# The place of one activation in VectorE's order, in two attention phases of a graph network

## What was changed

In VectorE's list of stages for the first two attention phases, `elu`, the activation of the home rows, stood last in a place, behind the stages of the dense rows (`A.vector`). Now it stands ahead of them. Each stage keeps its offset, its waits and its instructions; the lists of the other engines stay as they are.

```diff
                 if n < 2:
                     prime(v, s_w)
                     weave(v, [(difference, 0, 1, 0, U, 0), (weigh, 2, 1, 0, U, 0), (walk, 2, 1, 0, U, 1), (join, 2, 1, 0, U, 0),
-                              *A.vector(v, step, FIRST, GROUPS - FIRST, 0, BESIDE), (elu, 3, 1, 0, U, 0)], step,
+                              (elu, 3, 1, 0, U, 0), *A.vector(v, step, FIRST, GROUPS - FIRST, 0, BESIDE)], step,
                           tail=[(U + 3, extra), (U + 4, lambda: join(XI, XK, 1)), (U + 5, lambda: elu(XI, XK, 1))])
```

## The computation

```python
def _gat(x, src, dst, W, a_src, a_dst, b, concat):
    h = (x @ W).reshape(n, h_, c_)
    e = (h * a_src).sum(-1)[src] + (h * a_dst).sum(-1)[dst]
    e = jnp.where(e > 0, e, 0.2 * e)
    ...
    alpha = w / (denom[dst] + 1e-16)
    out = jax.ops.segment_sum(h[src] * alpha[:, :, None], dst, num_segments=n)
    out = out.reshape(n, h_ * c_) if concat else out.mean(axis=1)
    return out + b
...
h = jax.nn.elu(_gat(x, src, dst, W1, as1, ad1, b1, True) + x @ s1W + s1b)
h = jax.nn.elu(_gat(h, src, dst, W2, as2, ad2, b2, True) + h @ s2W + s2b)
h = jax.nn.elu(_gat(h, src, dst, W3, as3, ad3, b3, False) + h @ s3W + s3b)
```

## The kernel as it stood

| | before |
|---|---|
| median of 3 runs | 6268.81 us (6266.82 to 6270.44) |
| profiled execution | 6273.94 us, span 6272.1 us |
| TensorE (PE) busy | 4199.7 us, 67% of the span |
| VectorE (DVE) busy | 3988.8 us, 64% |
| ScalarE (ACT) busy | 3484.7 us, 56% |
| GpSimd (POOL) busy | 3922.6 us, 63% |
| DMA | 1248.42 MB, mean 199 GB/s |

### Profiler output for the unedited kernel

One profiled execution on the slowest core, in us unless ns is written; L12 is line 12 of the kernel. 1 busy time (PEld: TensorE's weight loads), 2 busy tenths in 40 slices (PEclk: granted clock), 3 DMA queues, 4 the chain that ended last, 5 costly groups with the idle time before them and its releaser, 6 DMA issues. The chain is left out here.

```text
span 6272.1 us, 88302 instructions
## 1 busy us (share of the span) xinstructions
PE 4199.7 (67%) x20807; PEld 3080.5 (49%) x20840; DVE 3988.8 (64%) x13563; ACT 3484.7 (56%) x8858; POOL 3922.6 (63%) x4450
## 2 busy tenths in 40 slices
PE   1333339997436666799979699976488860088885
PEld 0111124554225555677758588855477750044443
DVE  4444446666758888666643566654678760387776
ACT  0111114445868888788856355546466650088887
POOL 2777767773566666355547466657266657577776
PEclk8555559998557777899989899987699985599998
DMA  5222227644867777699979699976499970144443
GB/s 211 63 63 63 63 67 124 129 132 146 286 200 207 223 222 222 225 332 337 338 261 323 212 357 359 353 234 195 144 317 330 322 249 5 21 135 132 132 132 96
DMA packets 796519, 1248.42 MB, mean 199 GB/s; under 512 B 257432, under 2 KB 401572, under 8 KB 794344
## 3 DMA queue, kind: packets, MB, share of 16 engines
q1 hardware_dynamic: 669832, 1027.99, 49.5%
q0 software_dynamic: 126176, 214.79, 13.4%
HBM read 581.00 MB, written 669.13 MB: 199 GB/s over the span
## 5 line engine op out<-in xcount | busy, mean ns | idle before, releaser
L442 POOL DMA_INDIRECT g_got<-rows,srcb x588 | 575.0, 978 | 558.2 <-DVE g_diff L2135 410.4
L442 POOL DMA_INDIRECT g_seen<-sd,srcb x588 | 566.5, 963 | 248.6 <-issue 191.1
L442 POOL DMA_INDIRECT g_got<-rows,hidx x588 | 589.3, 1002 | 179.2 <-issue 178.9
L2306 PE MATMUL g_pY<-g3w,g_dT 128*128 128x512 f32 (+1 forms) x1568 | 558.8, 512 | 1.2 <-ACT g_heads L2365 1.1
L442 POOL DMA_INDIRECT l_got<-x,edge_idx x393 | 372.7, 948 | 208.6 <-DVE l_bu L1368 103.1
L442 POOL DMA_INDIRECT e_xs<-in_x,e_slot x392 | 384.0, 980 | 119.3 <-issue 119.3
L610 PE MATMUL e_psT<-ident,e_acc 128*128 128x128 f32 x196 | 93.3, 476 | 521.9 <-DVE e_acc L563 521.9
L637 ACT ACTIVATE e_attv<-e_logit,batt 128x1 f32<-128x1 f32 x196 | 57.7, 294 | 672.8 <-DVE e_logit L550 672.8
L2306 PEld LDWEIGHTS g_pY<-g3w,g_dT 128*128 128x128 f32 x1568 | 306.4, 201 | 228.5 <-issue 212.3
L1520 PE MATMUL g_bank<-g2d,g_hx 128*128 128x264 f32 x1568 | 406.3, 389 | 0.0
L2365 ACT ACTIVATE g_heads<-g_pY,g_s 128x128 f32<-128x128 f32 x1176 | 320.2, 392 | 109.8 <-PE g_pY L2306 109.5
(11 more groups left out here) (516 smaller groups left out, 14631.1 us busy)
## 6 DMA issues: line engine op xcount, KB each, us to landing
g_pre<-home_pre SPq DMA_DIRECT2D x198, 264.0 KB
rows<-g_h SPq DMA_DIRECT2D x198, 256.0 KB
rows<-l_hh SPq DMA_DIRECT2D x98, 512.0 KB, 5.1
turned<-l_hhT SPq DMA_DIRECT2D x98, 512.0 KB, 5.1
g_hx<-turned SPq DMA_DIRECT2D x98, 512.0 KB, 6.2
rows<-g_hh SPq DMA_DIRECT2D x98, 512.0 KB, 5.7
turned<-g_hhT SPq DMA_DIRECT2D x98, 512.0 KB, 5.6
accd<-g_acc SPq DMA_DIRECT2D x196, 256.0 KB, 3.3
```

Source lines behind the costliest of these rows:

```text
L442: return pool.indirect_dma_start(dst, None, table, bass.IndirectOffsetOnAxis(idx, 0))
L2306: last = pe.matmul(to, dT[:, k % 2, kb, t * P:(t + 1) * P], rhs, start=(kb == 0), stop=(kb == KB - 1))
```

## Timing with the edit

The kernel needs nearly the same time, 0.3% less.

The kernel after the change took 6252.1 us (median of 8 runs, 6242.44 to 6256.14), against 6269.64 us before (8 runs, 6264.77 to 6281.7): 17.5 us less. The ratio is 0.997, with a 95% interval of 0.9961 to 0.998.

What follows compares the result with a forecast made beforehand. The prediction took TensorE to bound the first phase (no gain) and nearly full DMA engines the second, where at most 30 us could come back and 5 us was taken: 6269 - 5 = 6264 us, range 6248 to 6276 us.

Steps and rivals of the forecast that it cites:

- The first phase gains nothing: First attention phase: a difference about 0.66 us sooner buys nothing, since TensorE, busy 199.57 of 200 us, never waits for VectorE.
- The activation fits wholly into the wait: Both phases: the 0.66 us home activation fits VectorE's wait for the dense exponential, 1.76 us a place, then 0.90 us.
- the strongest case against the change: First phase: dense activation 0.66 us later, banks freed later, TensorE waits; 16 us, so 6285 us; slower by over 0.2%: 0.11.
- The ceiling of the second phase: Second phase: at the most 46 places with moments, where TensorE waits for the difference, give back 0.66 us each, 30 us.
- The share that the DMA engines take back: Second phase: DMA engines at 0.99, so earlier gathers mostly become longer waits; 1 to 2% of some 600 us left.
- the part that gets through in the second phase: Second phase: the gain taken as left with the DMA engines full, 5 us.

## Review

### Why the forecast of a small gain held, and where its size was off

**The main cause.** In the second attention phase VectorE had a wait that a ready piece of work could fill. Between the edge units it waited for ScalarE's exponential of the dense rows in 34 of 92 places, 45.6 us in all, with the home rows' activation (0.68 us, its input made one place earlier) queued behind that wait. With the activation ahead of it, 20 such waits and 30.0 us are left. The next difference starts sooner by what went into the wait, and TensorE, which turns the difference, waited for it 23 times (21.4 us) instead of 44 times (29.5 us). With the new order in that phase alone the kernel took 6262.45 us against 6276.45 (ratio 0.9974, 0.9963 to 0.9985), 14.0 us less. With the home rows' activation moved ahead of the moments only, so that it still stood behind the wait, the kernel took 6275.65 us (ratio 1.0). With the activation ahead of the wait and as much VectorE time put back ahead of the difference, the gain was gone (6279.38 us, ratio 1.0002).

The waits of VectorE for the exponential, in the kernel before and then after (idle time in us, times; window 4516 to 5120 us):

```profile
L1923 DVE COPY g_lsd<-g_lpP x92: 174/177/185, 4536.5 to 5095.6; 128x24 f32<-128x24 f32 x92
its engine sat idle before it (us, times) until:
  ACT g_le L1916: 45.6, 34
```

```profile
L1923 DVE COPY g_lsd<-g_lpP x92: 167/175/184, 4521.6 to 5064.8; 128x24 f32<-128x24 f32 x92
its engine sat idle before it (us, times) until:
  ACT g_le L1916: 30.0, 20
```

The sum of these waits varies by itself: in the same window it was 34.4 us with the new order in the second phase alone, but also 35.5 us with the activation behind the wait and ahead of the moments, where nothing was gained. What separates the kernels with two buffers is how often TensorE waited for the difference in that phase: 44, 44 and 46 times in the three profiles with the activation behind the wait, 51 with the time put back, and 23 in both with the new order.

Most of this lies in the places with moments. In the kernel before, 29 of the 34 waits for the exponential lay in them, and VectorE never waited for gathered rows right behind them; behind the places without moments it did so in 35 of 47. Of TensorE's 44 waits for the difference 27 followed a place with moments, of the 23 after the change 11 did.

That a ready activation stood behind one that waited is what the Trainium skill states in "PSUM — Partial Sum Buffer", section "Engine vs sequencer instructions": the queues of ScalarE, VectorE and GpSimd are strictly first in, first out. The traces agree: the activation ran for 0.68 us (the median) in either order, and only its place in the list decided whether it used the wait.

**The first phase gains nothing: right.** The forecast said that TensorE is full there and never waits for VectorE. In the whole first phase TensorE waited for the difference 4 times, 4.0 us, which is next to nothing. With the new order in the first phase alone the kernel took 6281.83 us (ratio 1.0002). TensorE was busy for 199.57 of 200 us before and 199.80 after. The waits of the kernel before, and then of the kernel after (3620 to 4080 us: total us, times, longest), show where VectorE's saved time went:

```profile
DVE g_hsd L1537 <- ACT g_he L1528: 120.5, 72, 2.0
```

```profile
DVE g_hsd L1537 <- ACT g_he L1528: 100.1, 74, 1.5
...
DVE g_weighed L2141 <- PE g_pY L2306: 12.7, 65, 0.2
```

The wait for the dense exponential fell from 120.5 to 100.1 us, and VectorE now waits 12.7 us for TensorE's product instead, a wait that it didn't have there before. The pace stays TensorE's.

**The activation fits wholly into the wait: true for a part of the places only, without harm.** The forecast took 0.90 us of wait from one place of the second phase for every place. In 58 of the 92 places VectorE found the exponential ready, and there the dense rows' work starts later by the activation. That was the strongest case against the change: a full TensorE in the first phase would wait for its banks, for 16 us in all. It didn't happen. With the new order in the first phase alone the upper end of the interval is 1.0011, 7 us, and TensorE waited for banks that VectorE frees for 2.7 us before and for 3.4 us in that run.

**The ceiling of the second phase: right in kind, high in size.** The forecast was that at the most 46 places with moments give back 0.66 us each, 30 us. Of the 34 waits that there were, each can take in at most 0.66 us, and the shorter ones only their own length; summed over the timeline of the kernel before that is 20 us, an estimate. The waits shrank by 45.6 - 30.0 = 15.6 us, and the woven part by 16.4 us, between two profiles; with the order of that phase unchanged the woven part alone differed by up to 10 us.

**The share that the DMA engines take back: wrong, and this is the step that failed.** The forecast let only 5 us of those 30 through, since the DMA engines were at a share of 0.99 and earlier gathers would turn into longer waits for their rows or for the dense loads. Even its own estimate of what is left, 1 to 2% of some 600 us, is 6 to 12 us, and it took less. The waits for gathered rows didn't grow: VectorE's were 63.9 us before, 64.7 us after and 65.0 us with the new order in the second phase alone, which took 14.0 us off. TensorE's wait for a dense load was 45.6, 54.8 and 46.0 us in the same three kernels (4516 to 5120 us), so it grew by 9 us in one profile and not in the other.

A share of 0.99 wasn't the engines' limit. In the steady stretch of the first phase of the kernel before they were at 1.01 with 357 GB/s. In the second phase, from 4600 to 5000 us, they moved 328 GB/s at 0.99 before and, with a third buffer for the gathered rows and the new order, 346 GB/s at 1.02, and that kernel took 6229.84 us against 6269.92:

```profile
4600.00:5000.00 400.00, 341.89 (x2327) 301.16 (x2328) 316.34 (x820) 263.05 (x582) 265.66 (x259) 0.98 0.99 328
```

```profile
4600.00:5000.00 400.00, 354.12 (x2452) 321.02 (x2450) 332.27 (x868) 279.44 (x618) 277.95 (x275) 0.97 1.02 346
```

The Trainium skill says in "Perfetto Trace Analysis", section "Identifying the Most-Contended Engine", that for DMA the utilization of HBM is to be used instead of occupancy, as 16 engines make occupancy misleading. The measured 328 and 346 GB/s at shares of 0.99 and 1.02 agree with it: the share looked full at both.

**The time.** The forecast of 6264 us, from a sum of 5 us, was short of the measured 17.5 us of gain; the measured 6252.1 us lay in the lower part of the forecast range (6248 to 6276 us), and it is faster by over 0.2%, to which the forecast gave a chance of 0.25; the most likely outcome by the forecast, within 0.2%, didn't come. Two errors worked against each other in it: a ceiling of 30 us where the waits held 20, and 5 us let through where most of it came through. That the time lies in the range owes something to the width of the range. The term that was mis-sized is the part that gets through in the second phase: 5 us forecast, 14.0 us measured with that phase's order changed alone.

### What to carry to other kernels

Where an engine waits for another one in every round of a pipeline, look for work behind that wait in its list whose inputs are a round old, and put it ahead. Here the move paid only in the phase in which that engine's next result was waited for: 14 us there, and nothing that can be measured in the other phase. Count over the whole stretch in how many rounds the wait is there; one row of a timeline doesn't say it. A DMA share near 1 doesn't say that nothing can be won: compare the GB/s of several windows, and count whether the wait for the transfers really grows. To tell which effect of a reordering pays, put the same time back at the old spot, and also move the work without filling the wait.

### What the runs showed that was not expected

- From 4600 to 5000 us, in the second attention phase, the share of the DMA engines went from 0.99 to 1.02 between the kernel before and the one with a third buffer and the new order, while they moved 346 GB/s instead of 328; the share seemed to have no room, the throughput had 5%.
- A third buffer for the gathered rows took VectorE's wait for them from 63.9 us to nothing that the trace shows, and brought 31 us by itself (6238.98 us against 6269.92).
- With the old order the second attention phase's woven part took 595.6 us in one profile and 605.9 us in another.
- Work that nothing had changed, ahead of the first attention phase's woven part, ended 12.0 us apart in two profiles (3559.1 and 3547.1 us). A gain of 0.3% is read from the stretch where the change acts and from repeated runs, not from one pair of spans.
